# One attention layer and a mixture of experts: a single tile moved, POOL's subtractions cut up and extended, a 16-row router, and both ends shared between engines

**Profiler page.** How to read it: one execution, slowest core, us unless ns; L and a number is a source line. 1 busy time by engine, 2 the same in 40 slices (tenths; PEclk the granted TensorE clock), 3 DMA queues, 4 the chain that set the end, 5 groups by cost and what they waited for, 6 DMA issues and landing times.

```text
span 952.9 us, 17306 instructions
## 1 busy us (share of the span) xinstructions
PE 899.6 (94%) x5792; PEld 797.3 (84%) x5792; DVE 691.6 (73%) x1727; ACT 549.7 (58%) x1013; POOL 219.4 (23%) x156
## 2 busy tenths in 40 slices
PE   4999998998999989899999999999999999889994
PEld 3778787787788778799999999999999999879994
DVE  5789888889878589666665757576665998815746
ACT  6646655655646635466454555556455888734744
POOL 1000110001000000234353555535343555310000
PEclk9999999999999999999999999999999999989998
DMA  4142223223226422264565748565564877827302
GB/s 162 51 160 67 72 95 110 72 72 110 72 78 214 157 46 89 73 238 114 166 165 130 240 94 237 138 200 136 177 158 119 225 226 218 270 88 226 111 23 89
DMA packets 67255, 130.78 MB, mean 137 GB/s; under 512 B 13980, under 2 KB 52223, under 8 KB 59904
## 3 DMA queue, kind: packets, MB, share of 16 engines
q1 hardware_dynamic: 49872, 107.72, 33.6%
q0 software_dynamic: 13632, 18.69, 11.4%
q10 hardware_dynamic: 3696, 3.67, 1.1%
HBM read 98.18 MB, written 30.83 MB: 135 GB/s over the span
## 4 chain that ended last, share of the span: by engine, by line
PE 50%; DVE 8%; DMA 4%; issue 3%; ACT 1%; POOL 0%; DVEq 0%; SPq 0%; POOLq 0%; ACTq 0%
PE bank L1662 22%; PE bank L1737 21%; DMA k_wstage<-wall 3%; PE bank L1682 3%; PE bank L1688 3%; DVE s_hl L1583 2%; PE bank L1722 1%; DVE s_acc L1439 1%; DMA s_xb<-x_rows,s_token 1%; DVE s_until_map L1441 1%; DVE s_until_map L1440 0%; DVE k_wpj1l L1477 0%; POOL s_xb L1142 0%; DVE s_wfc0l L1477 0%; PE bank L1659 0%
## 5 line engine op out<-in xcount | busy, mean ns | idle before, releaser
L1268 ACT ACTIVATE s_h<-bank,k_bfc 128x512 f32<-128x512 f32 (+1 forms) x216 | 134.4, 622 | 204.9 <-PE bank L1737 183.4
L1583 DVE TENSOR_TENSOR s_hl<-s_h,s_hh 128x512 fp32r<-128x512 f32 (+1 forms) x216 | 131.8, 611 | 145.9 <-ACT s_hh L1272 144.8
L1152 POOL DMA_INDIRECT residual_sums<-s_y,s_dest x64 | 110.5, 1727 | 203.5 <-DVE s_y L1511 190.1
L1272 ACT ACTIVATE s_hh<-s_h 128x512 fp32r<-128x512 f32 (+1 forms) x216 | 122.9, 569 | 9.1
L1737 PE MATMUL bank<-k_uh,k_wfc1h 128*128 128x512 f32 (+1 forms) x384 | 121.8, 366 | 1.1 <-PEq L193 1.0
L1142 POOL DMA_INDIRECT s_xb<-x_rows,s_token x64 | 72.3, 1130 | 210.6 <-DVE s_dest L1453 174.2
L1662 PE MATMUL bank<-s_wpj0l,s_hh 128*128 128x256 f32 x384 | 108.1, 282 | 1.4 <-DVE s_hl L1583 1.4
L1662 PE MATMUL bank<-s_wpj0h,s_hh 128*128 128x256 f32 x384 | 107.9, 281 | 0.0
L1662 PE MATMUL bank<-s_wpj0h,s_hl 128*128 128x256 f32 x384 | 107.7, 280 | 0.0
L1662 PE MATMUL bank<-k_wpj1l,s_hh 128*128 128x256 f32 x352 | 101.2, 288 | 4.1 <-DVE s_hl L1583 4.0
L1662 PE MATMUL bank<-k_wpj1h,s_hl 128*128 128x256 f32 x352 | 99.8, 284 | 0.0
(11 more groups left out here) (338 smaller groups left out, 2204.6 us busy)
## 6 DMA issues: line engine op xcount, KB each, us to landing
k_wstage<-wall SPq DMA_DIRECT2D x42, 1024.0 KB, 6.3
s_acc<-wall SPq DMA_DIRECT2D x14, 1024.0 KB, 8.8
s_x_in<-x SPq DMA_DIRECT2D x8, 512.0 KB, 4.3
s_x_res<-x SPq DMA_DIRECT2D x8, 512.0 KB, 4.5
x_rows<-s_x SPq DMA_DIRECT2D x8, 512.0 KB, 3.5
residual_sums<-s_x SPq DMA_DIRECT2D x8, 512.0 KB, 4.2
x_parts<-s_x1h SPq DMA_DIRECT2D x8, 512.0 KB, 2.6
x_parts<-s_x1l SPq DMA_DIRECT2D x8, 512.0 KB, 3.3
```

Of the source, the lines that this page charges most:

```text
L1152: pool.indirect_dma_start(RES, bass.IndirectOffsetOnAxis(dest[:, at:at + 1].bitcast(U32), 0), y[:, t, :], None, bounds_check=N + S - 1, co ...
L1268: nc.scalar.activation(h[j % 2][:, cols], b[:, cols], ACT.Gelu_apprx_tanh, bias=bfc[w][:, j:j + 1]).then_inc(h_ev, 1)
L1272: nc.scalar.activation(hh[j % RING][:, cols], h[j % 2][:, cols], ACT.Copy).then_inc(hh_rd, 1)
L1583: tt(hl[j % RING][:, cols], h[j % 2][:, cols], hh[j % RING][:, cols].bitcast(F32), ALU.subtract).then_inc(hl_rd, 1)
```

**Starting point.**

| | before |
|---|---|
| median of 3 runs | 954.27 us |
| profiled execution, its span | 954.7 us, 952.9 us |
| TensorE matmuls busy | 899.6 us (94%) |
| VectorE busy | 691.6 us (73%) |
| ScalarE busy | 549.7 us (58%) |
| POOL busy | 219.4 us (23%) |
| attention, 48 to 325 us: TensorE busy | 267.28 us of 277 |
| first late block's start, 829.80 to 837.60 us: TensorE busy, DMA share | 0.07 us, 1.01 |
| after it, 837.60 to 858.00 us: TensorE busy, granted clock | 20.40 us, 0.88 |
| two subtractions for a low part on VectorE at 138.08 us | 1.29 us |
| four normalizing activations before the first transpose | 2.07 us |

**Reference program.**

```python
# x: 8 sequences x 512 tokens x 256; all float32; N = 4096 tokens in all
def attn(x):                      # groups of 64 tokens inside a sequence
    x  = _ln(x, ln1_w, ln1_b)
    qk = silu(x @ Wqk.T + bqk)    # 64 wide
    v  = silu(x @ Wv.T + bv)      # 512 wide
    quad_q, lin_q, quad_k, lin_k = rope(qk * gamma + beta)     # four heads
    quad = relu(quad_q @ quad_k.T / 64 + bias) ** 2 @ v        # in each group
    lin  = lin_q @ (lin_k.T @ v / n)
    gate = silu(x @ Wg.T + bg)
    return _ln((gate * (quad + lin)) @ Wo.T + bo, ln2_w, ln2_b)

def ffn(x):                       # one shared expert and 8 routed ones, top 2
    shared = gelu(x @ Wfc_s + bfc_s) @ Wproj_s + bproj_s       # 256 -> 1024 -> 256
    probs  = softmax(x @ Wr)      # 8 logits for each token
    topk_p, topk_i = top_k(probs, 2);  topk_p /= topk_p.sum()
    routed = sum over e of (gelu(x @ Wfc[e] + bfc[e]) @ Wproj[e] + bproj[e]) * gate[:, e]
    return shared + routed

x = layernorm(x + attn(x))
x = layernorm(x + ffn(x))
```

**Modification.**

- The seventh single tile moves from the first late shared block into big block 11 of 12 (`BIG - 2`), next to the one already in block 12; its loads move in SyncE's queue accordingly.
- POOL's low part of each shared weight is made in two halves, and POOL's pieces wait for the output product (`o_mm`) in place of the gating (`u_ml`).
- In block 1, VectorE's subtraction for the low part of chunks 3 to 7 is done by POOL.
- The router keeps the high and the low weights side by side (16 columns): one product of both with `x1h`, one of the high ones with `x1l`; the two halves of the logits are added on VectorE ahead of the routing.
- The first tile of x is loaded in two halves; ScalarE and VectorE share its normalization and the evacuation of its transposes.
- At the end the products of the last two chunks go in the order of output halves, additions and statistics follow each tile, and the last store is split in two. Pieces of the final normalization are scheduled at other chunks.

```diff
@@ -291,7 +292,10 @@
         def _(sp):
-            sp.dma_start(x_in[:, :, :], bidx(x_view, 0)).then_inc(ld_x, 16)
+            for h in range(2):
+                half = slice(h * TT // 2, (h + 1) * TT // 2)
+                sp.dma_start(x_in[:, half, :], bidx(x_view, 0)[:, half, :]).then_inc(ld_x0[h], 16)
+
             def load(done, *pairs):
@@ -303,6 +307,7 @@
             sp.wait_ge(xn_ready, 1)
+            sp.wait_ge(xn_rest, TT // 2)
             sp.dma_start(x_in[:, :, :], bidx(x_view, 1)).then_inc(ld_x, 16)
@@ -369,13 +374,16 @@
                 src = wstage[:, c, :].rearrange("p (k n) -> p k n", k=w[0].shape[1])
-                pool.wait_ge(u_ml, 4 * (2 + 2 * c) + 1)
+                rows = w[0].shape[1] // 2
+                pool.wait_ge(o_mm, 4 + 6 * c)
                 nc.gpsimd.tensor_scalar(w[0][:, :, :], src, 1.0, 0.0, ALU.mult, ALU.add).then_inc(split_s, 1)
-                pool.wait_ge(split_s, 2 * c + 1)
-                pool.wait_ge(u_ml, 4 * (3 + 2 * c) + 1)
-                nc.gpsimd.tensor_tensor(w[1][:, :, :], src, w[0][:, :, :].bitcast(F32), ALU.subtract).then_inc(split_s, 1)
-
-            pool.wait_ge(split_s, 4)
+                pool.wait_ge(split_s, 3 * c + 1)
+                for q in range(2):
+                    pool.wait_ge(o_mm, 4 + 6 * c + 2 * (q + 1))
+                    at = slice(q * rows, (q + 1) * rows)
+                    nc.gpsimd.tensor_tensor(w[1][:, at, :], src[:, at, :], w[0][:, at, :].bitcast(F32), ALU.subtract).then_inc(split_s, 1)
+
+            pool.wait_ge(split_s, 6)
@@ -489,15 +497,15 @@
                     act.wait_ge(lt_mm, c + 1)
-                    copy(lgT[0:NE, :], bank[7][0:NE, :]).then_inc(lt_ev, 1)
+                    copy(lgT[0:2 * NE, :], bank[7][0:2 * NE, :]).then_inc(lt_ev, 1)
                 if at(B):
...
             act.wait_ge(scale_rd, 1)
-            normed(xn, x_in, 0, xn_ready)
+            normed(xn, x_in, 0, xn_ready, range(TT // 2))
             act.wait_ge(ld_v0, 32)
-            x_transposed(0)
+            x_transposed(0, (0,))
             for n in (1, 2, 3):
@@ -644,17 +652,27 @@
-            dve.wait_ge(ld_x, 16)
-            stats([x_in[:, t, :] for t in range(TT)], 0)
+            stats([x_in[:, t, :] for t in range(TT)], 0, lambda t: t % 2 or dve.wait_ge(ld_x0[t // 2], 16))
             rstd(0, TT)
             shifts(0, TT)
+            for t in range(TT // 2, TT):
+                norm(xn[:, t, :], x_in[:, t, :], t).then_inc(xn_rest, 1)
...
             weights_lo(0)
-            xT_rest(0)
+            dve.wait_ge(ld_v0, 32)
+            dve.wait_ge(xT_mm, 2)
+            nc.vector.tensor_scalar(xT[:, 1, :], bank[0][:, :], vec[:, L1W + 1:L1W + 2], vec[:, L1B + 1:L1B + 2],
+                                    ALU.mult, ALU.add).then_inc(first_xT, 1)
+            dve.wait_ge(first_xT, 1)
+            dve.wait_ge(xTh_rd, 1)
+            nc.vector.tensor_copy(xTh[:, 1, :], xT[:, 1, :]).then_inc(xTh_rd, 1)
+            dve.wait_ge(xTh_rd, 2)
+            for c in range(KD):
+                tt(xTl[:, c, :], xT[:, c, :], xTh[:, c, :].bitcast(F32), ALU.subtract).then_inc(xTl_rd, 1)
             weights_lo(1)
@@ -853,19 +871,21 @@
                     if ahead:
-                        pe.wait_ge(xT_ev, 2 * (b + 1) + 1)
+                        pe.wait_ge(xT_ev, 2 * (b + 1))
                     if at(B):
...
                     for k in range(KD):
-                        last_i = three(bank[7][0:NE, :], wrh[:, k, :], wrl[:, k, :], x1h[:, k, :], x1l[:, k, :], k == 0, k == KD - 1)
+                        mm(bank[7][0:2 * NE, :], wr_parts[:, k, :], x1h[:, k, :], start=k == 0, stop=False)
+                        last_i = mm(bank[7][0:NE, :], wr_parts[:, k, 0:NE], x1l[:, k, :], start=False, stop=k == KD - 1)
                     last_i.then_inc(lt_mm, 1)
...
             pe.wait_ge(xn_ready, 1)
+            pe.wait_ge(xn_rest, TT // 2)
             transposes(xn, (7, 0), xT_mm)
@@ -983,9 +1003,8 @@
             ("T", 1)] + PLAIN[6:8]
-        ONE_LATE = PLAIN[0:1] + [("t", 0)] + PLAIN[1:2] + [("F", 0)] + PLAIN[2:3] + [("F", 1)] + PLAIN[3:4] + [("Y", 0)] + PLAIN[4:8]
-        ONE_IN = [1, 3, 5, 7, 9, 11, ROUTED]
-        assert len(ONE_IN) == ONES and ONE_IN[-2] == BIG - 1
+        ONE_IN = [1, 3, 5, 7, 9, BIG - 2, BIG - 1]
+        assert len(ONE_IN) == ONES
@@ -1015,11 +1034,12 @@
                   ("statistics", (7,)), ("rstd", (7,))]
-        AFTER = [(1, 0), (1, 2), (1, 3), (1, 5), (1, 6), (1, 7), (2, 2), (3, 2), (3, 3), (3, 4), (3, 5)]
+        AFTER = [(1, 0), (1, 2), (1, 3), (1, 5), (1, 6), (1, 7), (2, 2), (2, 3), (2, 4), (3, 2), (3, 3)]
         SUMS = {(LATE[0] + n, j): piece for (n, j), piece in zip(AFTER, PIECES)}
-        NORMS = {(LATE[0] + n, j): b for b, (n, j) in enumerate([(1, 5), (1, 6), (2, 1), (2, 3), (3, 5), (3, 6), (3, 7)])}
-        assert len(LATE) == 4 and FIRST == 4
+        NORMS = {(LATE[0] + n, j): b for b, (n, j) in enumerate([(1, 5), (1, 7), (2, 1), (2, 3), (2, 5), (2, 7), (3, 4)])}
+        assert len(LATE) == 4 and FIRST == 4 and len(SUMS) == len(PIECES) - 2
         HOT = 2 * NT // KH
+        BY_POOL = range(3, KH)
@@ -1043,8 +1063,7 @@
             single(ROUTED - 1)
-            blocks_fn(LATE[0], LATE[0] % 2, ONE_LATE, 0, one=one_of(ROUTED))
-            for n in LATE[1:]:
+            for n in LATE:
                 blocks_fn(n, n % 2, PLAIN, 0)
@@ -1100,9 +1119,9 @@
                 expert_of_one(m + 1)
-            expert(BIG - 2, side(BIG - 2))
-            expert(BIG - 1, side(BIG - 1))
-            expert_of_one(ONES - 2)
+            for r in (BIG - 2, BIG - 1):
+                expert(r, side(r))
+                expert_of_one(one_of(r))
             expert(BIG, side(BIG))
@@ -1112,7 +1131,6 @@
                 sp.dma_start(wstage[:, c, :], a["wall"][NE][:, c, :]).then_inc(ld_w[c], 16)
-            expert_of_one(ONES - 1)
             sp.wait_ge(h_ev, LATE[0] * KH - KH)
@@ -1125,9 +1143,11 @@
                 parts(n - ROUTED, n % 2)
-            sp.wait_ge(last_rd, TT)
-            sp.dma_start(out_view[B - 1], acc[:, (B - 1) * TT:, :]).then_inc(o_out, 16)
-            sp.wait_ge(o_out, 16 * B)
+            for h in range(2):
+                half = slice(h * TT // 2, (h + 1) * TT // 2)
+                sp.wait_ge(last_rd, half.stop)
+                sp.dma_start(out_view[B - 1][:, half, :], acc[:, (B - 1) * TT:, :][:, half, :]).then_inc(o_out, 16)
+            sp.wait_ge(o_out, 16 * (B + 1))
@@ -1169,6 +1189,10 @@
+            for j in BY_POOL:
+                pool.wait_ge(hh_rd, KH + j + 1)
+                pool.wait_ge(hl_rd, KH + j)
+                nc.gpsimd.tensor_tensor(hl[j % RING][:, :], h[j % 2][:, :], hh[j % RING][:, :].bitcast(F32), ALU.subtract).then_inc(hl_rd, 1)
             pool.wait_ge(map_rd, 1)
@@ -1307,8 +1331,10 @@
             def shifted_logits():
-                link(red(cnt[:, 0, :], logits[:, :, :], AX, ALU.max))
-                tt(rt[0][:, :, :], logits[:, :, :].rearrange("p t e -> p e t"), per_expert(cnt[:, 0, :]), ALU.subtract).then_inc(d_rd, 1)
+                by_token = rt[2][:, :, :].rearrange("p e t -> p (e t)").rearrange("p (t e) -> p t e", e=NE)
+                link(tt(by_token, logits[:, :, 0:NE], logits[:, :, NE:], ALU.add))
+                link(red(cnt[:, 0, :], by_token, AX, ALU.max))
+                tt(rt[0][:, :, :], by_token.rearrange("p t e -> p e t"), per_expert(cnt[:, 0, :]), ALU.subtract).then_inc(d_rd, 1)
@@ -1579,8 +1605,11 @@
                         continue
-                    dve.wait_ge(hh_rd, n * KH + j + 1)
-                    tt(hl[j % RING][:, cols], h[j % 2][:, cols], hh[j % RING][:, cols].bitcast(F32), ALU.subtract).then_inc(hl_rd, 1)
+                    if not (is_int(n) and n == 1 and j in BY_POOL):
+                        dve.wait_ge(hh_rd, n * KH + j + 1)
+                        if is_int(n) and n == 2 and j == 0:
+                            dve.wait_ge(hl_rd, 2 * KH)
+                        tt(hl[j % RING][:, cols], h[j % 2][:, cols], hh[j % RING][:, cols].bitcast(F32), ALU.subtract).then_inc(hl_rd, 1)
                     if is_int(n) and n == 1 and (n, j) in beside:
@@ -1617,9 +1646,21 @@
-            shared_result(LATE[-1], LATE[-1] % 2)
-            for piece in PIECES[len(SUMS):]:
-                total(*piece)
+            dve.wait_ge(ld_y[B - 1], 16)
+            at = (B - 1) * TT
+
+            def statistics_of(t):
+                dve.wait_ge(acc_rd, at + t + 1)
+                return nc.vector.bn_stats(st[:, (B - 1) % 2 * TT + t, :], acc[:, at + t, :])
+
+            for t in range(ST):
+                dve.wait_ge(last_mm, t // 2 + 1)
+                shared_y = yb[LATE[-1] % 2][t // 2][:, t % 2 * D:t % 2 * D + D]
+                tt(acc[:, at + t, :], shared_y, acc[:, at + t, :], ALU.add).then_inc(acc_rd, 1)
+                if t:
+                    statistics_of(t - 1)
+            link(statistics_of(ST - 1))
+            total(*PIECES[-1])
@@ -1767,8 +1808,17 @@
             order(tokens, pe)
```

(42 more changed lines are left out.)

**After the run.** Faster: a run takes 2.5% less time than it did.

The changed kernel took 931.06 us (median of 4 runs, 930.4 to 933.39) against 954.6 us before (4 runs): a ratio of 0.9748, 95% interval 0.9726 to 0.977, or 23.5 us faster. The execution that was profiled is the slowest of the four, 933.39 us with a span of 931.6 us, so sections read from the two traces add up to 952.9 - 931.6 = 21.3 us, 2 us less than the medians.

What follows compares the result with a forecast made beforehand. TensorE was taken to bound the kernel almost everywhere, busy 899.6 of 952.9 us. Terms 8.5 + 6 + 3.7 + 1.2 + 1.6 summed to 21 us, 20 taken: 934.5 us, range 928 to 943.

Steps and rivals of the forecast that it cites:

- The start: Before TensorE's first transpose, 11.1 us in: sharing the normalization was to save 1.2 us.
- The end: At the kernel's end: additions and statistics begin earlier and the store is split, 1.6 us won.
- The late wait: Before the first late shared block: moving the tile's 2 MB of weights removes the 7.8 us gap; 8.5 us with slow clock.
- POOL's subtractions: In attention: POOL holds VectorE and TensorE waits twice, 3.0 us each; halves behind the output product win 6 us.
- The router's products: In the router: two of six 512-column products dropped in each of 8 steps, 3.7 us won.
- The first routed stage: Five subtractions leave VectorE, one addition joins, POOL may freeze VectorE; counted 0, though TensorE's 3.6 us wait might go.
- The rival that adjacent blocks with single tiles starve for weights: Two adjacent blocks with single tiles lose another 8 us twice; part of the slower case, chance 0.03.
- The slow end: Whole kernel: POOL's freezes in nine new places, some 20 us, plus weight starvation; about 965 us, slower 0.03.

**Why the prediction held, and where its terms were off.**

**The main causes.** The kernel became 23.5 us faster (954.6 to 931.06 us) because TensorE, which bounds it, lost three stops and 16 products. Most of it are two kinds of idle time with the slow clock behind them: the wait before the late shared blocks, and VectorE being held by POOL in attention. Undone one at a time in the changed kernel, the tile's move cost 9.6 us (940.64), POOL's new splits 8.9 us (939.99), and the router 3.2 us (934.29): 21.7 us together, each known to 1 or 2 us. The start gave 1.5 us and the end 1.1 us by the traces alone, and POOL's chunks beside the routing took about 1 us back.

**The late wait, said to be the queue and worth 8.5 us: right, 9.6 us.** Before, TensorE stood for 7.8 us with the DMA share at 1.01. With the tile left in the big block and only 2 MB of unused data loaded at the old place, a 5.0 us wait and 8.2 us of time came back (939.25 us), so bytes ahead of the block's activations made the wait. From the issue of these activations to the block's first product it took 13.0 us before, 13.3 us with the unused data and 8.6 us in the changed kernel. Behind it the granted clock was 0.65 and six products took 2.90 us in place of 1.39: the stop costs 2.0 to 2.3 us beyond itself by the traces. The forecast counted less than that (8.5 us for a wait of 7.8 and the slow clock together). The tile's products cost 7.2 us wherever they stand.

**POOL's subtractions, said to be worth 6 us: mechanism right, term too small, 8.9 us.** The 6 us are TensorE's two waits of 3.0 us; the slow products behind them were named but added nothing, whether left out or set off against holds that the halves would still make. Neither fits: the old place cost the slow products too, and the halves cost nothing. A half, 2.37 us on POOL, holds VectorE in one operation of 1.71 us (0.17 otherwise), and TensorE didn't wait at all; from 122 to 159 us it was busy all 37.00 us. Left whole at the new place, the hold is 3.93 us, TensorE waits twice for 1.4 us, and the kernel takes 934.96 us. With the old splits put back, TensorE waited 2 x 3.1 us, products behind each wait followed at 0.43 us for 0.23 (about 1.6 us each time), and attention was 10.4 us longer by the trace, of which 1.6 us came back later, as said below.

The Trainium skill, on the page "SBUF — State Buffer", section "Who interferes with whom", says of the SBUF ports that VectorE and GpSimd share: "only the shared port pair causes contention, and it's an exclusive lock". By that rule one operation waits until the other is done, and isn't merely slowed. The traces agree: of two subtractions that take 1.29 us together and took 5.62 beside POOL's 5.04, the first kept its 0.69 us and the second ended 0.55 us after POOL's, while statistics reading PSUM kept their 0.76 us.

**The router's products, said to be worth 3.7 us: right within the noise, 3.2 us** with the added VectorE operation of 0.43 us in it. The trace shows only 2.0 us of it up to block 1: two waits of TensorE near attention's end are 0.7 us each with the old router and 1.1 and 1.2 us with the new one.

**The start, 1.2 us: 1.5. The end, 1.6 us: 1.1.** Both are read from the two traces; neither was undone by itself. At the end the interleaved additions save 0.4 us only (from the last low part to the last statistics 4.6 us before, 4.2 after), since the new order makes TensorE finish later: 2.34 us for 18 products, where 1.66 us for 12 followed that low part before.

**The first routed stage, counted as 0: right to be doubted, it lost.** Five subtractions left VectorE's chain (5 x 0.6 = 3.0 us), yet five of its operations grew by 4.8 us in all, and the chain from the first low part to the map became 1.0 us longer (52.96 to 54.0 us). With the subtractions given back to VectorE the kernel took 930.31 us, no slower. The hope that TensorE's wait of 3.6 us there would go was wrong: it became 5.5 us, as the map, not the low part, is what that stage runs at, and TensorE only waits later. By the traces the way from block 1 to a later big block lost 2.9 us. Most of the rest, 1.6 us, are products behind TensorE's wait for the first gathered tokens: the wait is 1.97 us before and 2.19 after, but behind it the granted clock is 1.00 before and 0.79 after. The length of the wait doesn't explain it: with the router as before it was 1.97 us too and the clock fell to 0.76. The clock fell in all five traces that have POOL's subtractions of the shared weights in halves, also in the one where VectorE makes all of block 1's low parts, and in none of the three that have them whole. What ties the two together stays open.

**The rival that adjacent blocks with single tiles starve for weights** had no part: TensorE waited for nothing from 400 to 740 us. The small blocks lost about 1 us (2.70 us ahead of the kernel before at their start, 1.71 us at their end), but that is no more than their spread: between the same two low parts it is 96.3 us before and 97.3 us after, and 95.1 to 97.9 us in the five other traces that have both single tiles in big blocks 11 and 12. The slow end that was named for this, 965 us, doesn't follow from its own terms either: 934.5 us with 20 and 16 us more is 970.5 us.

**The sum, 21 us, and the forecast, 934.5 us with 20 us of it, against 23.5 us and 931.06.** The terms that were too small (POOL 2.9 us, the late wait 1.1, the start 0.3) were partly made up for by those that were too large (the router 0.5, the end 0.5, the routed stage 1.0), so the total is nearer than the terms are.

**What to carry to other kernels.**

Price a wait of the bounding engine with what comes behind it: here stops of 3 to 8 us cost 1.6 to 2.3 us more each by the traces, in slow products. Before handing VectorE's work to POOL, add up what POOL's operation will hold: here a subtraction with both inputs in SBUF takes POOL about twice VectorE's time (1.29 us for 0.6) and holds a VectorE operation with two SBUF inputs until it ends, so it pays only where VectorE is idle, reads PSUM, or has slack longer than one piece. In a queue that one engine fills in program order, look at which bytes stand ahead of the first data that a bound stage needs; work with its own weights was moved at no cost to a stage with spare bandwidth (a DMA share of 0.61 from 403 to 700 us before).

**What the runs showed that was not expected.**

- POOL's holds reach tiny operations and casts: a cast of 128x8 took 1.18 us for 0.17, and an addition of 128x4 took 3.93 us for 0.17. Not all: a tensor_scalar of 128x1, with one input, kept its 0.15 us beside a subtraction of POOL's.
- The same POOL subtraction of 128x2048 took 5.04 us beside VectorE's long subtractions and 4.59 us beside one small operation. It was recorded from 0.03 us after the start of a VectorE subtraction of 0.69 us, so the 0.45 us are most likely POOL's own wait for that one; this wasn't tried by itself.
- The price of the late wait moved less than the wait: with 2 MB of unused loads it was 5.0 us where the tile's own loads made 7.5, and the kernel lost 8.2 us against 9.6. The difference of the two losses is within the noise.
